# A token-mixing pass of a 1024-wide layer on eight cores: the causal convolution moved to 32-by-32 tiles of TensorE, and the order of its units, statistics and casts rearranged

**Profile.** How to read it: one execution, slowest core, us unless ns; L and a number is a source line. 1 busy time by engine, 2 the same in 40 slices (tenths; PEclk the granted TensorE clock), 3 DMA queues, 4 the chain that set the end, 5 groups by cost and what they waited for, 6 DMA issues and landing times.

```text
span 2624.6 us, 37433 instructions; the slowest of 8 cores (2604.8 to 2624.6 us)
## 1 busy us (share of the span) xinstructions
PE 2492.2 (95%) x12906; PEld 1169.2 (45%) x12906; DVE 1086.7 (41%) x1765; ACT 783.6 (30%) x1242; POOL 463.9 (18%) x718
## 2 busy tenths in 40 slices
PE   4999999999899999999999999999999899999775
PEld 2444444444444444444444444444444455444321
DVE  5476666676111412414224233351331441255356
ACT  3455555555310110101201112011020344444322
POOL 2011111000100110201102011010020344444334
PEclk9999999999999999999999999999999999999987
DMA  9698888611974597796896998977675745689897
GB/s 178 104 138 124 142 142 139 105 73 40 253 189 177 197 242 209 235 230 205 220 225 238 215 246 203 248 242 256 209 266 206 259 166 160 189 279 303 218 301 269
DMA packets 152516, 527.32 MB, mean 201 GB/s; under 512 B 17415, under 2 KB 65159, under 8 KB 121232
## 3 DMA queue, kind: packets, MB, share of 16 engines
q1 hardware_dynamic: 64656, 354.14, 41.9%
q0 software_dynamic: 87392, 168.69, 32.4%
q10 hardware_dynamic: 288, 2.10, 0.2%
HBM read 471.76 MB, written 160.43 MB: 241 GB/s over the span
## 4 chain that ended last, share of the span: by engine, by line
PE 86%; DMA 7%; issue 1%; DVE 1%; POOL 1%; another core or an unknown queue 1%; SPq 1%; ACT 1%; DVEq 0%; POOLq 0%; ACTq 0%
PE pp L954 33%; PE pp L978 16%; PE pp L893 10%; PE pp L849 9%; PE pp L1082 4%; PE pp L1057 4%; PE pp L860 4%; PE pp L786 1%; DMA scr_y<-yev,DST 1%; DMA yb2L<-scr_y 1%; PE pp L868 1%; PE pp L1039 1%; DMA ring<-scr_w 1%; PE pp L1030 1%
## 5 line engine op out<-in xcount | busy, mean ns | idle before, releaser
L954 PE MATMUL pp<-h2Tin,ring 128*128 128x512 bf16 x4096 | 889.6, 380 | 7.1 <-DMA ring<-scr_w 6.2
L954 PEld LDWEIGHTS pp<-h2Tin,ring 128*128 128x128 bf16 x4096 | 400.7, 98 | 490.8 <-issue 11.8
L1598 ACT ACTIVATE slu<-pp 128x512 f32<-128x512 f32 x256 | 153.0, 598 | 1036.8 <-PE pp L954 1036.8
L978 PE MATMUL pp<-ring,gT 128*128 128x512 bf16 x2048 | 443.4, 379 | 0.0
L1396 DVE TENSOR_TENSOR gT<-slu,pp 128x512 bf16<-128x512 f32 x256 | 175.8, 687 | 573.4 <-PE pp L954 560.5
L978 PEld LDWEIGHTS pp<-ring,gT 128*128 128x128 bf16 x2048 | 199.8, 98 | 239.8
L1408 DVE TENSOR_TENSOR zb<-zb,pp 128x512 f32<-128x512 f32 x64 | 44.0, 687 | 374.3 <-PE pp L978 374.3
L691 POOL TENSOR_SCALAR rz<-mvz 128x1 f32<-128x1 f32 x32 | 7.1, 221 | 911.2 <-DVE mvz L1239 911.1
L1082 PE MATMUL pp<-page,hgT 128*128 x624 | 152.3, 388 | 16.1 <-ACT yev L1626 9.6
L1057 PE MATMUL pp<-page,xgT 128*128 x624 | 150.6, 385 | 0.0
L849 PE MATMUL pp<-hT,WdV 128*128 128x512 bf16 x512 | 122.6, 383 | 3.0 <-ACT hT L1504 3.0
(11 more groups left out here) (209 smaller groups left out, 2574.5 us busy)
## 6 DMA issues: line engine op xcount, KB each, us to landing
ring<-scr_w SPq DMA_DIRECT2D x192, 1024.0 KB, 9.2
xr<-x SPq DMA_DIRECT2D x32, 512.0 KB, 9.4
scr_mix<-xr SPq DMA_DIRECT2D x32, 512.0 KB, 3.2
zb<-scr_mix POOLq DMA_DIRECT2D x32, 512.0 KB, 14.8
xb<-x POOLq DMA_DIRECT2D x32, 512.0 KB, 9.2
scr_e<-W POOLq DMA_DIRECT2D x16, 1024.0 KB, 66.6
scr_x<-zb POOLq DMA_DIRECT2D x32, 512.0 KB, 6.9
page<-scr_e SPq DMA_DIRECT2D x16, 1024.0 KB, 7.3
```

Of the source, the lines that this page charges most:

```text
L954: i = pe.matmul(bank(2 * (fc % 2) + kind), wv[:, kc, (fc % 4) * P:(fc % 4 + 1) * P], src[:, kc, :], start=(kc == 0), stop=(kc == DC - 1))
L978: i = pe.matmul(bank(4 + tt), gT[:, 8 * q + fc, tt * P:(tt + 1) * P], wv[:, fc, :], start=(q == 0 and fc == 0), stop=(q == 3 and fc == 7))
L1598: s.activation(slu[fc % 2][:], bank(2 * (fc % 2)), AF.Silu).then_inc(silu_ready, 1)
```

**Old kernel.**

- median of 3 runs: 2638.12 us (2626.07 to 3101.38)
- the profiled execution's own time: 2626.35 us
- its span, slowest core: 2624.6 us (cores 2604.8 to 2624.6)
- granted TensorE clock, mean by core: 0.980 to 0.985
- busy share of the span: PE 95%, DVE 41%, ACT 30%, POOL 18%
- matmuls of the diagonal taps (L860): 448, 107.3 us busy

**Reference program.**

```python
x = layernorm(x)                              # T = 2048, D = 1024
h = rmsnorm(x, norm1_w)
local = causal_depthwise_conv(h, conv_w)      # 7 taps for each channel
decay = clip(sigmoid(h @ Wdecay + bdecay), 0.05, 0.95)
gate = sigmoid(h @ Wgate + bgate)
log_cumdecay = cumsum(log(decay), axis=1)
cumdecay = exp(log_cumdecay)
weighted = gate * h / maximum(shifted(cumdecay), 1e-7)
state = cumsum(weighted, axis=1) * cumdecay * state_scale
mem = (h @ Wk) @ M.T @ Wmem * mem_scale
mixed = x + concat([local, state, mem]) @ Wc + bc
h2 = rmsnorm(mixed, norm2_w)
```

**Modification.**

- The diagonal matrices become 128x32, with the diagonal of each 32 channels below each other. A tap of four chunks is now 16 matmuls of 32x32 by 512 columns, one at each of the 16 positions of the array: 224 of them for a block, in two groups (`convolve`), where there were 56 of 128x128. A bank receives 32 channels of each of four chunks, so the rows of Wc that multiply the local part are permuted on the host.
- The units of the first phase use the two pairs of banks in turn, in the order of `UNITS`; the transposes of h2 are two units among them, and the banks of the local part are emptied two at a time.
- The tiles are mixed in the order of `MIX`; the next block's rows are transposed in the middle of the fourth tile. The row statistics of the next block leave the decay chain and go around the first two mixed tiles.
- The squares for the second norm are separated from its scaling, and the scaling of a block's last tile moves into the next block.
- Eight of the 18 page casts are issued in blocks 6 and 7 of stage 1, the others by two in blocks 1 to 5 of stage 2 (before, three in each of blocks 0 to 5).
- The second half of the first x rows is loaded after the memory weights; h2 of the last block is transposed and stored a little later in stage 2; pages 13 and 15 of stage 3 are loaded earlier; the load of Ws2 waits for more.

```diff
--- before.py
+++ after.py
...
+UNITS = [("zz", 0), ("zz", 1), ("zz", 2), ("k", 0), ("zz", 3), ("zz", 4), ("h2", 0), ("zz", 5), ("h2", 1),
+         ("zz", 6), ("zz", 7)]
+
+MIX = [(0, 0, 16), (1, 0, 10), (0, 16, 18), (1, 10, 18), (2, 0, 18), (3, 0, 9), (3, 9, 18)]
+
+LOC_AT = {2: (0, 0), 3: (0, 2), 5: (1, 0), 6: (1, 2)}
...
-        diags = ab.take("diags", [P, DC * 7 * P], BF16)
+        diags = ab.take("diags", [P, DC * 7, 32], BF16)
...
+            w.wait_ge(wmem_in, 48)
...
+            for i in range(2):
+                w.wait_ge(x1_out[i], 16 * NB)
+            w.wait_ge(xn_ready, NT - 2)
+            load_page(13)
             w.wait_ge(sh1_acc, 12)
             load_page(4)
+            w.wait_ge(x1_ready, NT)
+            load_page(15)
             x1_landed(w)
             w.wait_ge(xn_ready, NT)
-            w.wait_ge(x1_ready, NT)
-            for i in range(13, 16):
-                load_page(i)
+            load_page(14)
...
+            block_rstd(0)
+            halo(0)
+            for F in range(NB):
+                if F:
+                    w.wait_ge(halo_ready, F + 1)
+                    for r in range((F - 1) * 5, min(F * 5, NCH)):
+                        cast_chunk(r)
+                    if F >= NB - 2:
+                        for i in range(4 * (F - NB + 2), 4 * (F - NB + 3)):
+                            cast_page(i)
...
-                if b < 6:
-                    for i in range(3 * b, 3 * b + 3):
+                if 1 <= b <= 5:
+                    for i in range(6 + 2 * b, 8 + 2 * b):
                         cast_page(i)
...
+            def convolve(F, g):
+
+
+                w.wait_ge(halo_ready, F + 1)
+                w.wait_ge(dve_setup, N_SETUP)
+                if g:
+                    w.wait_ge(loc_ready, F * DC + 4)
+                elif F > 0:
+                    w.wait_ge(mixed_ready, 2 * TPF * F)
+                for s in range(7):
+                    for ci in range(4):
+                        c = 4 * g + ci
+                        for r in range(4):
+                            rs = slice(32 * r, 32 * r + 32)
+                            i = pe.matmul(bank(4 + r)[32 * ci:32 * ci + 32, :], diags[rs, c * 7 + 6 - s],
+                                          hT[rs, c, HP - s:HP + FT - s], start=(s == 0), stop=(s == 6),
+                                          tile_position=(32 * r, 32 * ci))
+                i.then_inc(conv_acc, 1)
+
+            def mix(F, tt, k0, k1):
+
+                G = F * TPF + tt
+                pt = pairs[tt % 2]
+                if tt == 0:
+                    w.wait_ge(loc_ready, DC * (F + 1))
+                    w.wait_ge(kT_ready, 2 * (F + 1))
+                elif G >= 2 and k0 == 0:
+                    w.wait_ge(mixed_ready, 2 * (G - 1))
+                for kc in range(k0, k1):
+                    if kc < 8:
+                        lhs, rhs = locT[:, kc, tt * P:(tt + 1) * P], Wc1V[:, kc]
+                    elif kc < 10:
+                        lhs, rhs = kT[:, kc - 8, tt * P:(tt + 1) * P], YV[:, kc - 8]
+                    else:
+                        w.wait_ge(st_ready, F * DC + kc - 9)
+                        lhs, rhs = stT[:, kc - 10, tt * P:(tt + 1) * P], Wc2V[:, kc - 10]
+                    for hh in range(2):
+                        i = pe.matmul(half(pt, hh), lhs, half(rhs, hh), start=(kc == 0), stop=(kc == 17))
+                        if kc == 17:
+                            i.then_inc(comb_acc, 1)
...
-                for c in range(DC):
-                    N = F * DC + c
-                    if c >= 2:
-                        w.wait_ge(sig_ready, 2 * (N - 1))
-                    if F == 0:
-                        w.wait_ge(wz_in[c // 4], 32)
-                    for wv, b0 in ((WdV, 2 * (c % 2)), (WgV, 2 * (c % 2) + 1)):
-                        for kc in range(DC):
-                            i = pe.matmul(bank(b0), wv[:, kc, c * P:(c + 1) * P], hT[:, kc, HP:HP + FT],
-                                          start=(kc == 0), stop=(kc == DC - 1))
-                        i.then_inc(zz_acc, 1)
-                    if c >= 2:
-                        w.wait_ge(loc_ready, N - 1)
-                    elif F > 0:
-                        w.wait_ge(mixed_ready, 2 * TPF * F)
-                    w.wait_ge(halo_ready, F + 1)
-                    w.wait_ge(dve_setup, N_SETUP)
-                    for s in range(7):
-                        idx = c * 7 + (6 - s)
-                        i = pe.matmul(bank(4 + c % 2), diags[:, idx * P:(idx + 1) * P],
-                                      hT[:, c, HP - s:HP + FT - s], start=(s == 0), stop=(s == 6))
-                    i.then_inc(conv_acc, 1)
-                if F == 0:
-                    w.wait_ge(wk_in, 16)
-                for j in range(2):
-                    w.wait_ge(sig_ready, 2 * (F * DC + 7))
-                    for kc in range(DC):
-                        i = pe.matmul(bank(j), WkV[:, kc, j * P:(j + 1) * P], hT[:, kc, HP:HP + FT],
-                                      start=(kc == 0), stop=(kc == DC - 1))
-                    i.then_inc(k_acc, 1)
+                for u, (kind, c) in enumerate(UNITS):
+                    pair_emptied(F, u - 2)
+                    b0 = 2 * (u % 2)
+                    if kind == "zz":
+                        if F == 0:
+                            w.wait_ge(wz_in[c // 4], 32)
+                        for b, wv in ((b0, WdV), (b0 + 1, WgV)):
+                            for kc in range(DC):
+                                i = pe.matmul(bank(b), wv[:, kc, c * P:(c + 1) * P], hT[:, kc, HP:HP + FT],
+                                              start=(kc == 0), stop=(kc == DC - 1))
+                            i.then_inc(zz_acc, 1)
+                        if c in (1, 4):
+                            convolve(F, c // 4)
+                    elif kind == "k":
+                        if F == 0:
+                            w.wait_ge(wk_in, 16)
+                        for j in range(2):
+                            for kc in range(DC):
+                                i = pe.matmul(bank(b0 + j), WkV[:, kc, j * P:(j + 1) * P], hT[:, kc, HP:HP + FT],
+                                              start=(kc == 0), stop=(kc == DC - 1))
+                            i.then_inc(k_acc, 1)
+                    elif F:
+                        turn_h2(F - 1, c, (b0, b0 + 1))
                 if F == 0:
                     fold_memory()
                     w.wait_ge(wc_in, 32)
-                else:
-                    turn_h2(F - 1, (2, 3, 0, 1))
-                for tt in range(TPF):
-                    G = F * TPF + tt
-                    pt = pairs[tt % 2]
-                    if tt == 0:
-                        w.wait_ge(loc_ready, DC * (F + 1))
-                        w.wait_ge(kT_ready, 2 * (F + 1))
-                    elif G >= 2:
-                        w.wait_ge(mixed_ready, 2 * (G - 1))
-                    for kc in range(18):
-                        if kc < 8:
-                            lhs, rhs = locT[:, kc, tt * P:(tt + 1) * P], Wc1V[:, kc]
-                        elif kc < 10:
-                            lhs, rhs = kT[:, kc - 8, tt * P:(tt + 1) * P], YV[:, kc - 8]
-                        else:
-                            w.wait_ge(st_ready, F * DC + kc - 9)
-                            lhs, rhs = stT[:, kc - 10, tt * P:(tt + 1) * P], Wc2V[:, kc - 10]
-                        for hh in range(2):
-                            i = pe.matmul(half(pt, hh), lhs, half(rhs, hh), start=(kc == 0), stop=(kc == 17))
-                            if kc == 17:
-                                i.then_inc(comb_acc, 1)
-                    if tt == 1 and F + 1 < NB:
+                for tt, k0, k1 in MIX:
+                    if (tt, k0) == (3, 9) and F + 1 < NB:
                         turn_x(F + 1)
+                    mix(F, tt, k0, k1)
...
-            for idx in range(DC * 7):
-                v.tensor_scalar_mul(diags[:, idx * P:(idx + 1) * P], eye_f[:],
-                                    cw_c[:, idx:idx + 1]).then_inc(dve_setup, 1)
+            own.step(v.tensor_add(eye_s[:, 0], eye_f[:, 0:32], eye_f[:, 32:64]))
+            for q in range(2, 4):
+                own.sync()
+                own.step(v.tensor_add(eye_s[:, 0], eye_s[:, 0], eye_f[:, 32 * q:32 * q + 32]))
+            own.sync()
+            v.tensor_tensor(diags[:], *bass.broadcast_tensor_aps(eye_s[:], cw_c[:].rearrange("p (n o) -> p n o", o=1)),
+                            ALU.mult).then_inc(dve_setup, 1)
...
-                    if c % 2 == 1 and F + 1 < NB:
-                        row_stats((F + 1) * TPF + c // 2)
-                if F + 1 < NB:
-                    block_stats(F + 1)
                 for tt in range(TPF):
                     G = F * TPF + tt
                     w.wait_ge(hn_ready, G + 1)
                     own.step(v.scalar_tensor_tensor(xr[:, G % 8], xr[:, G % 8], R1c[:, G:G + 1], bcb[:],
```

(124 more changed lines are left out.)

69 lines of the change are left out of this document (23 added, 46 removed).

**Outcome.** The kernel now needs 0.96% less time.

The changed kernel takes 2604.22 us (median of 20 runs) against 2632.31 us (20 runs). In 8 of the 20 runs before and 5 of the 20 after, some cores ran at a lower granted clock and the time was up to 18% longer; over the other runs of both kernels the ratio is 0.9904, with a 95% interval of 0.9882 to 0.9925. It is faster by 1%, or 25 us.

The account below looks back on a forecast made before the run. TensorE was taken to bound stage 1, at 77.8 us a block. Stage 1 was to give 33 us, stage 3's pages 5 and the casts 2, together 40 from about 2628: likeliest 2588 us, range 2552 to 2628.

Parts of the forecast that it names:

- the class: Whole kernel's time: faster by over 2% 0.38, within 2% 0.54, slower by over 2% 0.08.
- a gain in the convolution: Stage 1: small tiles shorten the convolution, so a block saves about 6 us, counted for seven blocks.
- 33 were forecast: Stage 1 as a whole: 7 x 6 - 7 - 2 = 33 us gained.
- The small matmuls: Stage 1 convolution: 224 matmuls at 0.030 us with loads are 6.7 us; taken as 6 us a block with switching.
- the rival in which tiles with the same 32 rows run one after another: Stage 1 convolution stays 12.1 us a block, nothing saved, new waits leave 2632 us; no separate chance given.
- New waits: Stage 1: ScalarE needs 5.6 us to empty late transposes behind 3.9 us of mixing; about 1 us for each of seven blocks.
- fits, since the last states are wanted late: Stage 1 decay chain: two scans of 1.29 us among about 5.1 us a chunk, claimed to fit.
- Block 0: Stage 1's first block gains nothing: mixing already waits 3.4 us for Wc, and the longer wait may cost 2 us.
- The eight page casts: Casts moved into stage 1 blocks whose DMA was idle; worth 2 us.
- The earlier pages of stage 3: Pages loaded earlier remove up to 6.4 us of waiting in stage 3; taken as 5 us.

**Why the prediction was right, and where its steps were off.**

The time was forecast as 2588 us with a range of 2552 to 2628, most likely within 2%; it is 2604.22 us, a ratio of 0.990. The direction and the class came out, in part by luck: a gain in the convolution taken too small met a larger cost that was not seen, so that stage 1 gave 16 us (median of the cores) where 33 were forecast, and 7 us came from stage 2, from which nothing was expected.

**The main cause.** The kernel is faster because the first stage, which TensorE bounded, lost work: the convolution in small tiles takes 8.7 us less in each block (512 tokens) of 77.8 us, two bursts of 112 matmuls at 1.71 us for eight convolutions at 1.51 us. Over blocks 1 to 7 that is 60.6 us. Core 3 got 22.5 us of it (544 - 0.7 = 543.3 us before, 520.8 after, from the start of block 1 to the last mixing). The rest, 38.1 us, was given back inside the blocks: 12.7 us in pauses in which TensorE had nothing to wait for but its own instructions, 8.5 us waiting for the next block's normalized rows, 1.4 us for banks. In 23.8 us of that time the granted clock was 0.50, which cost about another 10 us. Some 3 us are matmuls that take longer in the new order (with the 128x128 taps in the new order TensorE was busy 3.2 us longer than before), and 2 us stay unassigned. Neither half of the change does it alone: with the tiles alone in the old order the ratio was 0.9987 (0.9951 to 1.0022), with the new order and the old 128x128 taps 1.0016 (0.9986 to 1.0047), with both 0.9904.

**The small matmuls: right in kind, mis-sized.** The forecast took 6 us for a block's convolution, from an issue bound of 0.030 us for each matmul with its load (the 8-column matmuls of stage 2). They take 1.71 us / 112 = 0.0153 us each, so a round of 16 costs 0.244 us, near the 0.216 us of one 512-column stream: all 16 positions stream at once, and the rival in which tiles with the same 32 rows run one after another (12.1 us a block) is out. The term was 3.4 us, and the saving 8.7, not 6. The Trainium skill, "TensorE: Matmul & The Clock Gate", section "Part 3: Packing small matmuls — row/col tiling", gives a measured speedup of 10.6 times for 16 tiles of this size. This trace shows more: if each small matmul alone took the 0.216 us of a large one (an estimate, no run shows it), 16 x 0.216 / 0.244 = 14 times, in a steady run with the loads included.

**New waits: 1 us a block was the right size for what was named, but the chain was another.** The forecast feared that ScalarE could not empty the late transposes in time. On no core did TensorE wait for that in blocks 1 to 7. What waited was the transposes themselves, 1.0 to 2.7 us a block, for rows that ScalarE normalizes at the end of a chain: VectorE's row statistics, now after the decays; GpSimd's powers; and the scaling of the first mixed tile, put ahead of the rows and itself waiting 7.9 us for GpSimd. With only these two ScalarE steps exchanged the waits were gone and the ratio was 0.9833 (0.9794 to 0.9872). The chain of waits of the changed kernel, block 2 of core 3 (start us, us, what; the longer pieces), shows it:

```profile
257.19 1.30 DVE cd L1235
259.44 1.30 DVE st_f L1242
262.15 1.29 DVE bns L1208 x2
263.65 1.27 DVE bns L1208 x2
266.82 1.20 DVE bns L1208 x2
268.24 1.27 DVE bns L1208 x2
269.98 1.10 POOL ve L658
272.58 1.01 POOL R1c L662
274.14 1.30 DVE xr L1265
277.03 4.61 ACT hn L1548 x4
281.89 3.28 PE pp L810 x32
```

It runs on VectorE through the whole block: eight decays at 4.9 us and the statistics. VectorE is not full (360 us busy of 520.8); what binds is the order of its work. That the decay chain "fits, since the last states are wanted late" was right of the new order only. In the old order with the tiles alone, 33.3 us of TensorE's waits over seven blocks of a core stood behind that chain, and the blocks stayed at 77.2 to 77.7 us, even the one in which TensorE stood still for 5.9 us. With the new order but the statistics back between the decays the ratio was 0.9951, against 0.9904. So what the rearrangement buys is room for VectorE's chain; with wide taps, where no room was needed, it costs 2.1 us a block.

**The step that was missing: a burst outruns the supply of instructions.** Nothing in the forecast priced the pauses of 1.4 to 6.4 us after or inside a burst. A burst is 224 instructions, loads included, in 1.71 us, 131 for each us; large matmuls take 2 in 0.216 us, 9 for each us. On all eight cores the pauses stand at the same instructions: in block 1 after the fourth large matmul behind the transposes, in block 3 before the last six small matmuls, in block 6 before the first large matmul behind the transposes, and on three cores in block 4 too. Their lengths differ from core to core: here core 3 in blocks 1 and 3 (start us, us, engine, line, instruction, idle before), where core 0 stood for 5.64 and 6.14 us:

```profile
167.14 1.89 PE L923 MATMUL pp<-hT,WdV 128*128 128x512 bf16 x4 [4.56 <-issue]
...
316.65 0.62 PE L858 MATMUL pp<-hT,diags 32*32 32x512 bf16 x6 [3.09 <-issue]
```

So the place belongs to the program, the length to something else. Counting names the place. In the trace of core 3 there are 1979, 4283 and 7867 TensorE instructions (matmuls, loads and waits) before the three pauses, 2304 = 9 x 256 and 3584 = 14 x 256 apart, and the pause in block 4 of the three other cores stands at 5563, again 14 x 256 behind the first. One DMA queue for instructions brings them by about as many: 32 packets of 16 KB for 8001 matmuls and loads in these blocks, 250 for each, and 23 packets for 5651 in the kernel before, 246 for each. The trace names the cause of the length too. In the pause of block 1 on core 3 (162.6 to 167.1 us) that queue brings one packet, which starts between 164 and 165 us (queue: packets, MB, share of 16 engines):

```profile
q0 software_dynamic: 99, 0.10, 104.2%
q8 instruction: 1, 0.02, 5.7%
```

The casts' queue fills the DMA engines meanwhile, and about 2 us after the packet's start TensorE goes on; so it is in all 27 pauses of the eight cores (2.2 to 3.5 us). The packet itself is hardly slower under the casts (1.2 us in block 6 of core 3, 1.4 us there without them); it starts late. The one that ends the pause of block 6 starts 4.2 to 5.3 us after TensorE began on the 256 instructions before it, which are mostly the burst and last it 2.8 us on core 3; without the page casts it starts 0.0 to 0.6 us before that, on all eight cores. The runs confirm both halves. With the eight page casts out of stage 1, block 6's DMA share fell from 0.77 to 0.20 and its pause, 3.8 to 5.3 us on every core, was gone; where other casts stayed, the pause stayed on all cores in block 1 and on six in block 3. With each burst cut in two, the pauses of a core fell from 12 to 17 us to 3 to 6 us, and with the old 128x128 taps under the same casts there was none over 1 us. The Trainium skill, "Runtime: NRT & Kernel Launch", section "Instruction fetch mechanics", says that instructions come in blocks of 16 KiB (256) by the sequencer's own DMA queue; the trace agrees (32 packets of 0.52 MB in all over blocks 1 to 7, and pauses multiples of 256 apart). The Trainium skill says there too that the fetch is hidden by the rate of issue; here the measurement decides, and it was not.

A pause costs more than its length. On core 3 the granted clock was 0.50, the 1.2 GHz level, in these five stretches of blocks 1 to 7, each about a pause or right behind a wait of over 2 us (stretch, length, busy us of PE, PEld, DVE, ACT, POOL, granted clock, DMA share, GB/s):

```profile
166.20:173.00 6.80, 5.86 (x20) 2.55 (x21) 0.98 (x2) 1.15 (x2) 0.00 (x0) 0.50 1.05 99
282.20:285.60 3.40, 3.40 (x32) 3.07 (x30) 0.00 (x0) 3.31 (x7) 0.81 (x2) 0.51 0.62 135
316.40:319.80 3.40, 3.15 (x25) 2.15 (x25) 2.43 (x5) 1.41 (x3) 0.00 (x0) 0.50 1.13 110
504.10:507.50 3.40, 3.40 (x18) 1.75 (x16) 0.00 (x0) 3.40 (x8) 0.53 (x1) 0.50 0.00 0
538.20:545.00 6.80, 5.02 (x12) 1.72 (x12) 1.61 (x4) 0.69 (x1) 0.00 (x0) 0.50 1.02 103
```

TensorE is busy in 20.8 us of them, half of which, about 10 us, the clock cost: 7 us at the three pauses, 3.4 us behind two waits for normalized rows. So of the 38.1 us given back about 20 hang on the pauses and 12 on the rows.

**The small terms.** Block 0 was forecast to lose 2 us, and lost 2 to 4 (block 1 starts at 136.3 us, before at 134.0, on core 3; medians of the cores 135.4 and 131.9). The eight page casts were to give 2 us because they "fall into blocks whose DMA was idle"; idle DMA engines were what kept instructions coming, and without the casts the ratio was 0.9854 (0.9798 to 0.9910), which makes them more likely a loss, though the intervals overlap. The earlier pages of stage 3 were to give 5 us of a wait of 6.4 us: on the same core (7) it is 7.7 us after, in two parts, and as a median of the cores it went from 5.8 to 5.0 us, so the term was worth under 1 us, and stage 3 as a whole is no shorter (583.5 us before, 586.5 after, medians of the cores). Stage 2 gave about 7.5 us that were not forecast (core 3: 1357.6 to 1350.1 us); its wait for the ring in block 0, 5.9 us there and 4.0 to 6.1 us on all cores, is gone. Ahead of stage 2, seven cores wait 2.7 to 5.8 us for h2Tin where the longest wait before was 1.3 us, which took most of that back; without the page casts in stage 1 that wait is gone as well.

**What stays open.** The 2 us unassigned. Which part of the rearrangement makes stage 2 shorter: with the eight page casts back in stage 2 it was 1349 us long too, so it is not they. Also how much of the 17 us by which stage 1 ended earlier with cut bursts or without the casts is theirs: each kernel has one profile, and the casts' one was 7 us ahead at a point where nothing differed yet. Not tried were a faster chain on VectorE, and the cut bursts, the rows first and the casts out of stage 1 in one kernel.

**What to carry to other kernels.**

Work taken off the engine that bounds is worth only as much as the next chain leaves room: before shortening 12 us to 3, add up the block on the second engine (here 39 us of decays and 6 of statistics in one order) and see where its last result is wanted. Let the order of a second engine follow what the first wants next: two exchanged steps of ScalarE were worth as much again as most of the change. And when many small instructions replace few large ones, count instructions for each microsecond, cut the bursts apart, and keep bulk DMA away from them; a pause that stands at the same instruction on every core, with no semaphore to wait for, is the sign.

**What the runs showed of the hardware.**

Sixteen 32x32 matmuls of 512 columns, each with its own weight load, take 0.244 us in a steady run, against 0.216 us for one 128x128 matmul; 1792 of them were busy for 29.1 us. TensorE used up 224 instructions in 1.71 us and stood 1.4 to 6.4 us at the same instructions on all eight cores, multiples of 256 instructions apart, until a packet of instructions came that had started late behind the casts. About those pauses and behind waits of over 2 us the granted clock was 0.50 for 3.4 or 6.8 us. An addition and a power of GpSimd on 128x4 elements took 1.10 and 1.01 us in the chain of waits, about as long as a whole 128x1024 scaling on ScalarE (1.15 us).
